# Rope's sum by an accumulating DMA in SBUF, and a new order of jobs, in a two-expert macaron block

**Profiler page.** How to read it: one execution, slowest core, us unless ns; L and a number is a source line. 1 busy time by engine, 2 the same in 40 slices (tenths; PEclk the granted TensorE clock), 3 DMA queues, 4 the chain that set the end, 5 groups by cost and what they waited for, 6 DMA issues and landing times.

```text
span 257.3 us, 4589 instructions
## 1 busy us (share of the span) xinstructions
PE 250.5 (97%) x1530; PEld 217.0 (84%) x1530; DVE 211.1 (82%) x536; ACT 195.1 (76%) x236; POOL 82.8 (32%) x90
## 2 busy tenths in 40 slices
PE   7999999999999999999999999999999999999994
PEld 6889999998898879899879899888678687887894
DVE  4666578798589799999999999999999997675622
ACT  1364665866999877959848989999989957979550
POOL 5244207900029601886502947400306002000000
PEclk9999999999999999999999999999999999999999
DMA  6799559847000275521600700700006000670032
GB/s 161 239 281 325 83 151 316 208 168 255 12 3 1 28 127 195 60 25 36 234 0 0 85 0 0 248 0 0 0 8 243 0 0 3 181 210 17 0 84 83
DMA packets 21975, 26.18 MB, mean 102 GB/s; under 512 B 1280, under 2 KB 17152, under 8 KB 21952
## 3 DMA queue, kind: packets, MB, share of 16 engines
q1 hardware_dynamic: 15312, 22.39, 26.5%
q0 software_dynamic: 5280, 2.88, 9.3%
q10 hardware_dynamic: 1360, 0.62, 0.9%
HBM read 16.98 MB, written 6.29 MB: 90 GB/s over the span
## 4 chain that ended last, share of the span: by engine, by line
PE 92%; DMA 2%; ACT 2%; DVE 2%; issue 1%; SPq 0%; DVEq 0%; ACTq 0%
PE hid_ps L845 33%; PE y_ps L873 28%; PE y_ps L898 11%; PE aux_ps L984 6%; PE aux_ps L940 4%; PE aux_ps L1016 3%; PE aux_ps L1005 3%; PE y_ps L917 1%; PE aux_ps L965 1%; DMA xt<-x_dram 1%; ACT hid L639 1%; DMA m_tok<-wpack_dram 1%; ACT late L729 1%; PE y_ps L1028 1%; DVE f_stat L1097 1%
## 5 line engine op out<-in xcount | busy, mean ns | idle before, releaser
L845 PE MATMUL hid_ps<-z_hi,w_parts 128*128 128x512 f32 x256 | 84.0, 410 | 0.2 <-ACT w_parts L592 0.2
L873 PEld LDWEIGHTS y_ps<-w_sb,hid 128*128 128x128 f32 x640 | 77.1, 192 | 4.4 <-issue 1.3
L873 PE MATMUL y_ps<-w_sb,hid 128*128 128x128 f32 x640 | 78.2, 275 | 0.4 <-ACT hid L639 0.4
L639 ACT ACTIVATE hid<-hid_ps,w_sb 128x1024 f32<-128x1024 f32 x56 | 61.9, 1109 | 16.7 <-PE hid_ps L845 16.4
L845 PEld LDWEIGHTS hid_ps<-z_hi,w_parts 128*128 128x128 f32 x256 | 45.3, 189 | 9.3 <-issue 1.4
L845 PE MATMUL hid_ps<-z_lo,w_parts 128*128 128x512 f32 x128 | 40.1, 394 | 0.0
L1231 DVE TENSOR_TENSOR hid_lo<-hid,hid_hi 128x1024 fp32r<-128x1024 f32 x19 | 22.9, 1219 | 7.8 <-ACT hid_hi L646 7.8
L845 PEld LDWEIGHTS hid_ps<-z_lo,w_parts 128*128 128x128 f32 x128 | 24.1, 188 | 5.6
L646 ACT ACTIVATE hid_hi<-hid 128x1024 fp32r<-128x1024 f32 x19 | 19.6, 1055 | 1.3 <-PE y_ps L898 1.2
L486 POOL TENSOR_SCALAR bias_tok<-w_sb,coef 128x128 f32<-128x128 f32 x10 | 7.2, 728 | 39.3 <-DMA w_sb<-wpack_dram 25.4
L1118 DVE TENSOR_SCALAR f_tok<-xt,f_mv,f_rstd 128x128 f32<-128x128 f32 x64 | 17.7, 350 | 2.0 <-POOL f_rstd L464 1.9
(11 more groups left out here) (147 smaller groups left out, 460.5 us busy)
## 6 DMA issues: line engine op xcount, KB each, us to landing
w_parts<-w_split SPq DMA_DIRECT2D x12, 512.0 KB, 3.6
w_split<-mix_tmp SPq DMA_DIRECT2D x8, 512.0 KB, 4.8
w_sb<-wpack_dram SPq DMA_DIRECT2D x9, 322.5 KB, 3.9
xt<-bias_tok POOLq DMA_DIRECT2D x5, 512.0 KB, 6.8
late<-wpack_dram SPq DMA_DIRECT2D x2, 1024.0 KB, 7.1
w_sb<-wpack_dram SPq DMA_DIRECT2D x6, 258.5 KB, 4.5
xt<-x_dram SPq DMA_DIRECT2D x3, 512.0 KB, 8.5
out_dram<-xt SPq DMA_DIRECT2D x3, 512.0 KB, 3.2
```

The lines of the kernel that those rows point to most:

```text
L639: nc.scalar.activation(hid[:, slot % HBUF, :], hid_ps[:, slot % 2, :], ACT.Gelu, bias=bias).then_inc(hid_ready, 1)
L845: last = nc.tensor.matmul(hid_ps[:, slot % 2, cols], w, z[:, q % 2, cols], start=first, stop=end)
L873: last = nc.tensor.matmul(y_ps[:, cols], hid[:, slot % HBUF, cols], w_sb[:, q % 2, k, W2_AT + f * P:W2_AT + (f + 1) * P], start=t == 0 and ...
```

**Timings so far.**

| | us |
|---|---|
| median of 3 runs (259.01 to 259.12) | 259.08 |
| span of the profiled execution | 257.3 |
| TensorE busy | 250.5 (97%) |
| VectorE busy | 211.1 (82%) |
| ScalarE busy | 195.1 (76%) |
| GpSimd busy | 82.8 (32%) |

**Task.**

```python
x = x + 0.5 * ffn(layernorm(x))            # two experts of eight: gelu(z @ w1[e] + b1[e]) @ w2[e] + b2[e]
x = x + mixer(layernorm(x))
x = x + 0.5 * ffn(layernorm(x))

def mixer(x):
    xc = silu(causal_conv(rmsnorm(x) ...))
    dt_raw, v, gate_raw = split(xc @ in_proj_w, 3)
    dt = clip(softplus(dt_raw + dt_bias), 0.001, 2.0)
    v_rot = concat([v1 * cos - v2 * sin, v1 * sin + v2 * cos])     # rope
    v_in = v_rot * dt
    final = chunked_decay_scan(v_in, -dt)
    return x + (mix_heads(final) * sigmoid(gate_raw)) @ out_proj_w
```

**Patch.** VectorE's sum `va + vb` is taken out, and GpSimd's queue starts a DMA from `vb` to `va` in SBUF that adds as it writes. Its semaphore counts 16 for each transfer. The ticks of nearly all jobs are set anew; ticks of VectorE, GpSimd and SyncE now only rank the jobs of that engine. The diff also has code for making two other sums by DMA, whose lists are empty here, so none of it runs.

```diff
+ADDED_PASSES = ()
+ADDED_MIXERS = ()
...
     "pe": {
-        "f_norm": {1: 189, 2: 389, 3: 809, 4: 1149, 5: 1509, 6: 1829, 7: 2166},
-        "f_route": {1: 249, 2: 509, 3: 949, 4: 1189, 5: 1549, 6: 1860, 7: 2186},
+        "f_norm": {1: 196, 2: 390, 3: 762, 4: 1150, 5: 1522, 6: 1853, 7: 2163},
+        "f_route": {1: 207, 2: 542, 3: 956, 4: 1194, 5: 1557, 6: 1882, 7: 2189},
...
     "dve": {
-        "c_split_rest": {0: 90, 1: 115},
+        "c_split_rest": {0: 2, 1: 5},
...
-        "f_normalise": {1: 124, 2: 278, 3: 650, 4: 1113, 5: 1493, 6: 1822, 7: 2149},
+        "f_normalise": {1: 3, 2: 12, 3: 153, 4: 1019, 5: 1336, 6: 2249, 7: 2933},
...
-        "m_cos": {0: 779, 1: 1135, 2: 1472, 3: 1814},
-        "m_sin": {0: 802, 1: 1169, 2: 1515, 3: 1869},
-        "m_u": {0: 813, 1: 1206, 2: 1528, 3: 1926},
-        "m_u2": {0: 830, 1: 1228, 2: 1557, 3: 1960},
+        "m_cos": {0: 219, 1: 1011, 2: 1268, 3: 2332},
+        "m_sin": {0: 224, 1: 903, 2: 1332, 3: 2338},
+        "m_u2": {0: 373, 1: 1065, 2: 1505, 3: 2493},
...
-        "s_lo": {40: 1737, 41: 1748, 42: 1806, 44: 1840, ...
+        "s_lo": {40: 1744, 41: 1834, 42: 2155, 44: 2345, ...
...
     "act": {
-        "c_split_rest": {0: 19, 1: 60},
+        "c_split_rest": {0: 70, 1: 149},
...
-        "y_out": {5: 1992, 6: 2310, 7: 2540},
+        "y_out": {5: 1998, 6: 2326, 7: 2526},
...
     "pool": {
...
+        "m_rotate": {0: 175, 1: 744, 2: 1770, 3: 2711},
...
+            def add_rotated(b):
+
+                pool.wait_ge(v_sin, b + 1)
+                pool.wait_ge(v_cos, b + 1)
+                pool.dma_start(va[:, :], vb[:, :], accum_op=ALU.add).then_inc(v_rot, 16)
...
@@ def mixer_swap(b):  (ScalarE)
                 if b:
-                    act.wait_ge(v_rot, b)
+                    act.wait_ge(v_rot, 16 * b)
...
-            def mixer_input(b):
-
-                dve.wait_ge(v_sin, b + 1)
-                dve.wait_ge(v_cos, b + 1)
-                V.tensor_tensor(va[:, :], va[:, :], vb[:, :], ALU.add).then_inc(v_rot, 1)
-
             def mixer_times_dt(b):
                 dve.wait_ge(dt_done, b + 1)
-                dve.wait_ge(v_rot, b + 1)
+                dve.wait_ge(v_rot, 16 * (b + 1))
```

More of the change, by code:

```diff
@@ L59 @@
-        "y_turn_y": {5: 2206, 6: 2426, 7: 2600},
+        "f_norm": {1: 196, 2: 390, 3: 762, 4: 1150, 5: 1522, 6: 1853, 7: 2163},
+        "f_route": {1: 207, 2: 542, 3: 956, 4: 1194, 5: 1557, 6: 1882, 7: 2189},
+        "m_norm": {0: 462, 1: 826, 2: 1239, 3: 1473},
+        "m_dt": {0: 634, 1: 1025, 2: 1345, 3: 1721},
+        "m_v": {0: 661, 1: 1059, 2: 1396, 3: 1773},
+        "m_gate": {0: 927, 1: 1266, 2: 1597, 3: 1924},
+        "m_heads": {0: 974, 1: 1310, 2: 1674, 3: 2042},
+        "m_out": {0: 998, 1: 1321, 2: 1688, 3: 2067},
@@ L60 @@
+        "y_turn_y": {5: 2295, 6: 2367, 7: 3134},
     },
     "dve": {
-        "c_split_rest": {0: 90, 1: 115},
[L63 to L66, removed]
-        "f_normalise": {1: 124, 2: 278, 3: 650, 4: 1113, 5: 1493, 6: 1822, 7: 2149},
-        "f_scale_w2": {0: 253, 1: 521, 2: 862, 3: 1185, 4: 1441, 5: 1713, 6: 2054, 7: 2341},
@@ L69 @@
[L69 to L76, removed]
[3 rows of a table removed]
-        "m_silu": {0: 611, 1: 998, 2: 1329, 3: 1658},
@@ L81 @@
[L81 to L84, removed]
-        "m_cos": {0: 779, 1: 1135, 2: 1472, 3: 1814},
-        "m_sin": {0: 802, 1: 1169, 2: 1515, 3: 1869},
-        "m_u": {0: 813, 1: 1206, 2: 1528, 3: 1926},
-        "m_u2": {0: 830, 1: 1228, 2: 1557, 3: 1960},
-        "m_scan": {0: 866, 1: 1241, 2: 1592, 3: 1971},
@@ new lines @@
+        "c_proj": {0: 10},
+        "c_pre_lo": {0: 4, 1: 15, 2: 18, 3: 19, 4: 20, 5: 24, 6: 30, 7: 31},
+        "c_mixer": {0: 14},
+        "f_stats": {1: 1, 2: 7, 3: 22, 4: 683, 5: 1259, 6: 1861, 7: 2895},
+        "f_normalise": {1: 3, 2: 12, 3: 153, 4: 1019, 5: 1336, 6: 2249, 7: 2933},
+        "f_scale_w2": {0: 6, 1: 25, 2: 348, 3: 715, 4: 1335, 5: 1821, 6: 2535, 7: 3588},
+        "f_split_z": {1: 8, 2: 52, 3: 369, 4: 1023, 5: 1500, 6: 2360, 7: 3046},
+        "f_route": {1: 9, 2: 29, 3: 441, 4: 1064, 5: 1472, 6: 2355, 7: 3000},
@@ new lines @@
+        "f_split_w1": {1: 13},
+        "f_coef": {1: 11, 2: 201, 3: 622, 4: 1089, 5: 1660, 6: 2425, 7: 3390},
+        "f_bias": {5: 2230, 6: 2988, 7: 4013},
+        "m_stats": {0: 17, 1: 305, 2: 796, 3: 1241},
+        "m_normalise": {0: 21, 1: 327, 2: 1020, 3: 1296},
+        "m_clip": {0: 23, 1: 352, 2: 1090, 3: 1333},
[3 rows of a table added]
+        "m_silu": {0: 32, 1: 624, 2: 1186, 3: 1627},
+        "m_silu_lo": {0: 33, 1: 671, 2: 1217, 3: 1666},
+        "m_decay": {0: 169, 1: 802, 2: 1267, 3: 2078},
+        "m_dstep": {0: 221, 1: 1022, 2: 1315, 3: 2361},
@@ new lines @@
+        "m_carry": {0: 178, 1: 918, 2: 1280, 3: 2353},
+        "m_cos": {0: 219, 1: 1011, 2: 1268, 3: 2332},
+        "m_sin": {0: 224, 1: 903, 2: 1332, 3: 2338},
+        "m_u2": {0: 373, 1: 1065, 2: 1505, 3: 2493},
+        "m_scan": {0: 377, 1: 1076, 2: 1512, 3: 2502},
+        "m_scan2": {0: 386, 1: 1124, 2: 1639, 3: 2503},
+        "m_gated": {0: 615, 1: 1172, 2: 1668, 3: 2568},
+        "m_add": {0: 627, 1: 1205, 2: 1778, 3: 2850},
+        "s_lo": {40: 1744, 41: 1834, 42: 2155, 44: 2345, 45: 2386, 46: 2442, 48: 2567, 49: 2589, 50: 2901, 51: 2914,
+            52: 2989, 53: 3178, 54: 3359, 55: 3384, 56: 3694, 57: 3726, 58: 3730, 59: 3764, 60: 3978},
@@ L96 @@
+        "y_update": {0: 16, 1: 206, 2: 703, 3: 1235, 4: 1694, 5: 3414, 6: 4368, 7: 4377},
     },
     "act": {
-        "c_split_rest": {0: 19, 1: 60},
[L99 to L113, removed]
@@ L114 @@
-        "s_hi": {40: 1693, 41: 1706, 42: 1740, 44: 1813, 45: 1893, 46: 1906, 48: 1976, 49: 2020, 50: 2100,
-            51: 2130, 52: 2140, 53: 2213, 54: 2226, 55: 2260, 56: 2290, 57: 2340, 58: 2413, 59: 2426, 60: 2460},
-        "y_out": {5: 1992, 6: 2310, 7: 2540},
+        "c_split_rest": {0: 70, 1: 149},
+        "c_pre_hi": {0: 186, 1: 282, 2: 318, 3: 330, 4: 356, 5: 364, 6: 492, 7: 545},
+        "c_proj_hi": {0: 217},
+        "f_turn": {1: 196, 2: 418, 3: 761, 4: 1147, 5: 1524, 6: 1873, 7: 2155},
@@ new lines @@
+        "f_split_w1": {1: 316},
+        "f_tanh": {1: 249, 2: 566, 3: 981, 4: 1218, 5: 1594, 6: 1905, 7: 2195},
+        "f_split_w2": {5: 1682, 6: 1930, 7: 2313},
+        "m_scale": {0: 461, 1: 831, 2: 1230, 3: 1475},
+        "m_tap": {0: 486, 1: 907, 2: 1237, 3: 1493},
+        "m_silu": {0: 553, 1: 987, 2: 1296, 3: 1581},
+        "m_silu_hi": {0: 573, 1: 988, 2: 1328, 3: 1618},
+        "m_dt": {0: 611, 1: 1014, 2: 1357, 3: 1718},
+        "m_residual": {0: 681, 1: 1083, 2: 1401, 3: 1647},
@@ L117 @@
+        "m_swap": {0: 664, 1: 1045, 2: 1389, 3: 1794},
+        "m_decay": {0: 877, 1: 1181, 2: 1529, 3: 1924},
+        "m_gate": {0: 927, 1: 1275, 2: 1609, 3: 1962},
+        "s_hi": {40: 1657, 41: 1699, 42: 1728, 44: 1835, 45: 1897, 46: 1901, 48: 1989, 49: 2016, 50: 2068, 51: 2104,
+            52: 2146, 53: 2163, 54: 2203, 55: 2246, 56: 2296, 57: 2346, 58: 2384, 59: 2403, 60: 2450},
+        "y_out": {5: 1998, 6: 2326, 7: 2526},
+        "y_evict": {},
+        "m_evict": {},
     },
     "pool": {
-        "f_rstd": {1: 40, 2: 194, 3: 512, 4: 1070, 5: 1466, 6: 1591, 7: 1950},
@@ L120 @@
[L120 to L123, removed]
+        "f_rstd": {1: 1, 2: 3, 3: 86, 4: 520, 5: 1421, 6: 2422, 7: 3994},
+        "f_bias": {0: 2, 1: 37, 2: 476, 3: 921, 4: 1090},
+        "m_rms": {0: 47, 1: 261, 2: 713, 3: 1420},
+        "m_affine": {0: 121, 1: 307, 2: 1165, 3: 1431},
+        "m_carry": {0: 155, 1: 852, 2: 1796, 3: 2810},
@@ L124 @@
+        "y_add": {},
+        "m_add": {},
+        "m_rotate": {0: 175, 1: 744, 2: 1770, 3: 2711},
     },
     "sp": {
-        "c_pre_out": {0: 342, 1: 349, 2: 374, 3: 385, 4: 497, 5: 503, 6: 509, 7: 565},
-        "f_load": {1: 310, 2: 601, 3: 966, 4: 1207, 5: 1572, 6: 1896, 7: 2206},
-        "y_store": {4: 2250, 5: 2335, 6: 2535},
+        "c_pre_out": {0: 1, 1: 3, 2: 4, 3: 5, 4: 6, 5: 404, 6: 775, 7: 1180},
+        "f_load": {1: 2, 2: 1200, 3: 1462, 4: 1740, 5: 1965, 6: 2139, 7: 2597},
@@ L129 @@
+        "y_store": {4: 2679, 5: 2896, 6: 3991},
     },
@@ L283, in macaron_kernel @@
         tail_up, x_final = sem("tail_up"), sem("x_final")
+        y_evicted, y_added, out_evicted, mix_added = sem("y_evicted"), sem("y_added"), sem("out_evicted"), sem("mix_added")
         y_head_done, bias_step, bias_added = sem("y_head_done"), sem("bias_step"), sem("bias_added")
@@ L321, in token_passes, with added_passes, updated_halves, added_mixers @@
             return sum(in_tokens(p) for p in range(q))
+        def added_passes(q):
+            return sum(p in ADDED_PASSES for p in range(q))
+        def updated_halves(q):
+            return 2 * sum(p not in ADDED_PASSES for p in range(q))
+        def added_mixers(b):
+            return sum(a in ADDED_MIXERS for a in range(b))
+        def mixed_halves(b):
+            return 2 * sum(a not in ADDED_MIXERS for a in range(b))
```

(94 more changed lines are left out.)

**After the run.**

| | before | after |
|---|---|---|
| median, us | 259.08 (259.00 to 259.45, 5 runs) | 260.12 (259.79 to 260.47, 5 runs) |
| span of the profiled execution, us | 257.3 | 258.3 (its own time 260.47, the slowest of the five) |

A forecast was written before the change was run, and what follows sets the result against it. The prediction took TensorE to bound the kernel. From 259.08 us it took 0.4 for the opening's split and 0.6 for a GELU wait, and added 0.3 for mixer 1, giving 258.4 us, range 257.5 to 259.8.

The forecast's parts named there:

- TensorE bounds the kernel, and the sums taken from VectorE bring nothing by themselves: Whole kernel: TensorE busy 250.5 of 257.3 us; VectorE's four sums, some 4.9 us, bring nothing to the end by themselves.
- Splitting the first expert's weights behind slot 0's GELU gives back 0.4 us: Opening: ScalarE's split of the first expert's remaining weights goes behind slot 0's GELU, giving back about 0.4 us.
- A wait of 0.6 us for a GELU may go, as the output of pass 6 moves behind slot 57's GELU: Line 898: slot 57's GELU no longer waits for the end of pass 6, which may remove TensorE's 0.6 us wait.
- The sum takes about 6.8 us to land, and mixer 3's reader hardly waits: Mixer 3: transfer lands after about 6.8 us; with the sine product some 1.2 us earlier, the reader should hardly wait.
- Normalising pass 4 behind mixer 1's products costs 0.3 us: Mixer 1: both products move ahead of VectorE's normalising of pass 4, costing perhaps 0.3 us at TensorE.
- The sum of it all: 259.08 less 0.4 less 0.6 plus 0.3: Whole kernel: opening and GELU gains subtracted from the time before, mixer 1's cost added, giving 258.4 us.
- The way to the other side: sums that land late, or products that hold up the normalising, in mixers 1 to 3, 260.5 us: Mixers 1 to 3: TensorE stands about 0.6 us in each and gains fail, making 260.5 us; slower had chance 0.22.

**Why the prediction was wrong.**

The prediction was 258.4 us (257.5 to 259.8); the measured time is 260.12, on the other side of 259.08. The main cause of the slowdown is a place that the prediction did not look at. In the new order VectorE makes the low parts of the hidden features of slots 50 and 51 (two subtractions of 1.2 us, each with two inputs in SBUF) just while GpSimd makes the reciprocal deviation of pass 7, the last pass. GpSimd's two small operations took 1.13 and 2.48 us instead of 0.25 and 1.67, VectorE's normalising started at 216.27 instead of 214.66 us, and TensorE, which turns (transposes) the normalised tiles, came out 1.47 us later. That is shown from both sides: with only the three places of these splits in the order (ScalarE's two parts and VectorE's second subtraction) set back in the changed kernel the time fell from 260.12 to 258.98 us; with VectorE's second subtraction alone moved it fell to 259.44; and with only these three places put into the kernel before, which has no transfer, the time rose from 259.09 to 260.63 us.

Point by point:

- *TensorE bounds the kernel, and the sums taken from VectorE bring nothing by themselves.* TensorE bounds it, in both kernels. In the old order TensorE waited for none of the sums; no run takes them away there with nothing in their place, so the second half is not shown. In the new order it is false: with VectorE's sum back in it, right behind the later product, the kernel took 262.59 us, 2.47 more, since the sums of mixers 0 and 1 then push back the statistics or the tiles of a normalising that TensorE waits for. Nor does the transfer do without the new order as it was placed: three transfers put into the old one took 262.51 us.
- *Splitting the first expert's weights behind slot 0's GELU gives back 0.4 us.* Held. From the first expert matmul to slot 0's second product it was 3.47 us (11.33 to 14.80) and is 3.09 (11.74 to 14.83). The profiled execution of the changed kernel began its first expert matmul 0.41 us later, so the gain does not show in it as an earlier start. That start varies: in the kernel with VectorE's second subtraction moved, whose opening is the same, it was 11.27 us, and slot 0's second product began at 14.36, 0.44 us earlier than before. By mixer 0's head mix TensorE is 0.21 us behind before; most of that appears where the routing of pass 1 moved ahead of slot 3's second product.
- *A wait of 0.6 us for a GELU may go, as the output of pass 6 moves behind slot 57's GELU.* The wait went, for another reason. It stood at 185.96 us, where ScalarE copied the partner halves for mixer 3's rope (182.60 to 184.67) ahead of the GELU that TensorE needed. The new order copies them after that GELU. About half was given back at once: TensorE then waits 0.33 us for a weight load at 197.12. The lines before were these:

```profile
182.60 2.07 ACT L729 ACTIVATE late<-aux_ps 64x1024 f32<-64x1024 f32 x2
...
184.70 2.12 ACT L639 ACTIVATE hid<-hid_ps,w_sb 128x1024 f32<-128x1024 f32 x2
...
185.96 1.96 PE L898 MATMUL y_ps<-hid,w_sb 128*128 128x512 f32 x4 [0.56 <-ACT hid L639]
```

- *The sum takes about 6.8 us to land, and mixer 3's reader hardly waits.* It lands after 4.6 us, and none of its readers held TensorE up. Mixer 3's reader starts at 196.81 against 197.09 before.
- *Normalising pass 4 behind mixer 1's products costs 0.3 us.* It cost nothing. The turning of pass 4 came 0.22 us later than before (115.22 against 115.00), which is the lag of 0.21 us that was there already at mixer 0.
- *The sum of it all: 259.08 less 0.4 less 0.6 plus 0.3.* This is the step that failed. It lacks a term of +1.47 us for pass 7. For costs the prediction looked only at the rope's products and sums, and otherwise at the places where TensorE had waited before. The turning of pass 7 was not among them because it had just no wait: VectorE began its tiles at 214.66 and TensorE came at 216.53. A GpSimd pair longer by 1.69 us used up that margin. The gains were smaller than forecast, too: counted from its first expert matmul, TensorE was 0.48 us ahead of before at mixer 3's head mix, where 0.7 was forecast, and 0.99 behind after pass 7's turning. With the collision taken out the trace shows 0.55 us ahead at both places, but the median, 258.98 us, is only 0.11 below before, and the interval of its ratio to before, 0.9989 to 1.0029, includes 1. So a gain in the time is not shown even without the collision.
- *The way to the other side: sums that land late, or products that hold up the normalising, in mixers 1 to 3, 260.5 us.* That this is near the measured time is luck, as none of these delays occurred: up to mixer 3 the changed kernel was level. Nor do its own terms give 260.5: three times 0.6 us without the gains make 260.9.

**What to carry to other kernels.**

When jobs are reordered, the waits of the kernel before show only where it was late; look also at every job that the bounding engine met with a microsecond or two to spare, and at what now runs beside the chain that feeds it. A small GpSimd operation on such a chain should not start under a long VectorE operation of a kind that held one up here, above all one with two inputs in SBUF: moving one such subtraction was worth 0.68 us. A sum moved from VectorE to a DMA trades 1.2 us of an engine for 4.6 us of latency, so the operands have to come that much earlier in the order: three such transfers in the old order made the kernel 3.4 us slower, and no reader waited for one in the new order.

**What the runs showed of the hardware.**

Around pass 7, GpSimd's operations were held up by VectorE's subtraction only where they began during it. The power of eight columns took 1.67 us before although a subtraction ran from 0.15 to 1.38 us after its start, and that subtraction took its usual 1.23; begun during a subtraction, the same operation took 2.48. The addition of epsilon took 0.25 us beside an idle VectorE and 1.13 under a subtraction; with one of the two subtractions moved away it ended at 213.27 us, 0.11 us after the subtraction that was left (213.16).

By the times, a VectorE operation with one input does it as well. In the kernel before, pass 6's addition of epsilon began under a `tensor_scalar` of 128x1024 (180.24 to 180.93 us) and took 0.77 us, to 0.09 us after its end. The power of pass 4 took 2.22 us, although it had begun 1.51 us ahead of such an operation; it ended 0.04 us after it. In the kernel before with early splits this power began at 106.42 us, 0.07 earlier, and took 1.68 us. The lines of the kernel before:

```profile
106.49 2.22 POOL L464 TENSOR_TENSOR f_rstd<-f_ve,neg_half 128x8 f32<-128x8 f32 x1
...
108.00 0.67 DVE L1320 TENSOR_SCALAR mix_tmp<-mix_tmp 128x1024 f32<-128x1024 f32 x1
...
180.25 0.77 POOL L474 TENSOR_SCALAR f_ve<-f_mv 128x8 f32<-128x8 f32 x1 [16.22 <-DVE f_mv L1100]
```

The Trainium skill, page "SBUF — State Buffer", section "SBUF: two separate sides", says that a VectorE operation with two SBUF inputs and a GpSimd operation that reads SBUF exclude each other on a shared pair of ports, and that whichever starts first keeps the pair for its whole instruction. The first half agrees with the trace (1.13 us instead of 0.25, and 2.48 instead of 1.67). The second does not for a GpSimd operation that came first, and there the measurement decides: a subtraction that began 0.15 us after the power ran its usual 1.23 us.

The accumulating transfer of 512 KB inside SBUF landed 4.6 us after its issue, and its issue took 0.96 us of GpSimd's time; the one that adds a broadcast bias to the same size took 8.0 us and 1.6 us in the same kernel.
